# Routed expert rows added in DRAM by an indirect scatter instead of read back and added in SBUF

### What is the reference?

```python
scores = sigmoid(x @ w_router.T)
topk_w, topk_i = top_k(scores, 2)
topk_w = topk_w / topk_w.sum(-1)
comb = zeros(T, 8).at[arange(T), topk_i].add(topk_w)
expert_out = (silu(x @ wg[e].T) * (x @ wu[e].T)) @ wd[e].T      # for each e, I = 640
out = sum over e of comb[:, e] * expert_out[e]
out = out + sum over j of (silu(x @ sg[j].T) * (x @ su[j].T)) @ sd[j].T   # 2 shared experts
x = x + out                                                     # x before the norm is added back
```

### What does the change do?

The shared experts' result in `res` is stored to the output in four parts, three of them while the second shared expert is still computed and the last one after it. The slot loop's eviction multiplies each row by its routing weight, and the scatter goes to the output itself with an add in the DMA, each one after the one before has landed. For that each slot's tag holds two numbers, the token's row and its weight; the weight is turned to one value per partition by a second transpose. Slots without a token get weight 0 and a row in 128 extra rows behind the output, which are zeroed at the start. The read back, the adds and the stores at the end are taken out.

```diff
-        slot_row = nc.dram_tensor("slot_row", (SLOTS * P, 1), F32).ap()
-        chosen_y = nc.dram_tensor("chosen_y", (TOPK * TILES * P + SLOTS * P, DM), F32).ap()
+        slot_tag = nc.dram_tensor("slot_tag", (SLOTS * P, 2), F32).ap()
...
+            sp_.dma_start(out_d[TILES * P:(TILES + 1) * P, :], zero[:]).then_inc(dump_zeroed, 16)
...
+            store = lambda q: sp_.dma_start(res_dram(out_d)[:, q * CH:(q + 1) * CH, :], res[:, q * CH:(q + 1) * CH, :]).then_inc(res_stored, 16)
+            for q in range(CH - 1):
+                sp_.wait_ge(added, TILES + (q + 1) * CH)
+                store(q)
             sp_.wait_ge(rows_sent, 16 * TOPK * TILES)
-            sp_.dma_start(by_slot_tile, slot_row.rearrange("(s p) o -> s (p o)", p=P)).then_inc(rows_loaded, 16)
+            sp_.dma_start(by_slot_tile, slot_tag.rearrange("(s p) o -> s (p o)", p=P)).then_inc(rows_loaded, 16)
...
             sp_.dma_start(xs, slot_tile(slot_x, 1)).then_inc(xs_next_loaded, 16)
+            sp_.wait_ge(added, NSH * TILES)
+            store(CH - 1)
...
             sp_.wait_ge(ry_saved, 16 * SLOTS)
-            for g in range(GROUPS):
-                ts_ = slice(g * TILES // GROUPS, (g + 1) * TILES // GROUPS)
-                rows_ = chosen_y[0:TOPK * TILES * P, :].rearrange("(k t p) d -> p k t d", k=TOPK, p=P)
-                for k in range(TOPK):
-                    sp_.dma_start(picked[:, k, ts_, :], rows_[:, k, ts_, :]).then_inc(picked_loaded[g], 16)
-            for g in range(GROUPS):
...
-                sp_.dma_start(res_dram(out_d)[:, ts_, :], res[:, ts_, :]).then_inc(stored, 16)
...
         @block.gpsimd
-                    pool.indirect_dma_start(slot_row, to_slot(k, t), row_of[:, k, t:t + 1], None).then_inc(rows_sent, 16)
+                    pool.indirect_dma_start(slot_tag, to_slot(k, t), tag[:, k, t, :], None).then_inc(rows_sent, 16)
...
             def send(n):
 
+                if n:
+                    pool.wait_ge(ry_saved, 16 * n)
+                else:
+                    pool.wait_ge(res_stored, 16 * CH)
+                    pool.wait_ge(dump_zeroed, 16)
                 pool.wait_ge(ry_ready, n + 1)
-                pool.indirect_dma_start(chosen_y, bass.IndirectOffsetOnAxis(ap=slot_rows[:, n:n + 1], axis=0), ry[:], None).then_inc(ry_saved, 16)
+                pool.indirect_dma_start(out_d, bass.IndirectOffsetOnAxis(ap=slot_rows[:, n:n + 1], axis=0), ry[:], None,
+                                        bounds_check=(TILES + 1) * P - 1, compute_op=ALU.add).then_inc(ry_saved, 16)
...
-            for t in range(POOL_ADDS - 1, TILES, POOL_ADDS):
...
-                    pool.tensor_tensor(res[:, t, :], picked[:, k, t, :], res[:, t, :], ALU.add).then_inc(pool_added, 1)
...
         @block.scalar
             def result(n):
                 act.wait_ge(ry_ps, n + 1)
                 act.wait_ge(ry_saved, 16 * n)
-                act.activation(ry[:], bank[6][:, 0:DM], ACT.Copy).then_inc(ry_ready, 1)
+                act.activation(ry[:], bank[6][:, 0:DM], ACT.Identity, scale=slot_ws[:, bass.ds(n, 1)]).then_inc(ry_ready, 1)
...
         @block.vector
+            def number_pads():
+
+                dve.wait_ge(numbers_ready, 5)
+                dve.tensor_scalar(late_i[:], slot_rows[:], P - 1, None, ALU.bitwise_and).then_inc(pad_step, 1)
+                dve.wait_ge(pad_step, 2)
+                dve.tensor_copy(expert_f[:], late_i[:]).then_inc(pad_step, 1)
+                dve.wait_ge(pad_step, 3)
+                dve.tensor_scalar(no_tag[:, :, 0], expert_f[:], float(TILES * P), None, ALU.add).then_inc(pad_step, 1)
...
             dve.tensor_copy(slot_rows[:], bank[6][:, 0:SLOTS]).then_inc(rows_ready, 1)
+            dve.tensor_copy(slot_ws[:], bank[6][:, SLOTS:2 * SLOTS]).then_inc(rows_ready, 1)
...
-                    dve.scalar_tensor_tensor(res[:, t, :], picked[:, k, t, :], slot_w[:, k, t:t + 1], res[:, t, :],
-                                             ALU.mult, ALU.add).then_inc(added, 1)
...
         @block.tensor
-            pe.transpose(bank[6][:, 0:SLOTS], by_slot_tile, ident[0:SLOTS, 0:SLOTS]).then_inc(rows_ps, 1)
+            for i in range(2):
+                last = pe.transpose(bank[6][:, i * SLOTS:(i + 1) * SLOTS], by_slot_tile.rearrange("s (p o) -> s p o", o=2)[:, :, i], ident[0:SLOTS, 0:SLOTS])
+            last.then_inc(rows_ps, 1)
```

More of the change, by code:

```diff
@@ L163, in program @@
         stage = [wres[:, i, :] for i in stage_at]
-        picked = wres[:].rearrange("p e n -> p (e n)")[:, 0:TOPK * TILES * DM].rearrange("p (k t d) -> p k t d", k=TOPK, t=TILES)
         rt = rb("rt", [P, 5, TILES * NE])
@@ L175, in program @@
         slot = rb("slot", [P, 2, TOPK, TILES])
-        slot_w = rb("slot_w", [P, TOPK, TILES])
         slot_i = rb("slot_i", [P, TOPK, TILES], mybir.dt.uint32)
@@ L181, in program @@
         late_i = rb("late_i", [P, SLOTS], mybir.dt.int32)
-        row_of = rb("row_of", [P, TOPK, TILES])
-        no_row = rb("no_row", [P, SLOTS])
+        tag = rb("tag", [P, TOPK, TILES, 2])
+        no_tag = rb("no_tag", [P, SLOTS, 2])
         slot_rows = rb("slot_rows", [P, SLOTS], mybir.dt.int32)
+        slot_ws = expert_f
         xg = rb("xg", [P, SENT, DM])
-        by_slot_tile = xg[0:SLOTS, 0, 0:P]
+        by_slot_tile = xg[0:SLOTS, 0, :]
         xs = xg[:, 1, :]
@@ L249, in program @@
         w_high_ready, w_low_ready = ([sem(f"{n}_ready{i}") for i in range(DOWN1 + 1)] for n in ("w_high", "w_low"))
-        GROUPS = 8
-        POOL_ADDS = 3
         xs_next_loaded = sem("xs_next_loaded")
-        weighed, pool_added = sem("weighed"), sem("pool_added")
+        dump_zeroed, res_stored, pad_step = sem("dump_zeroed"), sem("res_stored"), sem("pad_step")
         late_loaded, counts_used, rows_filled, rows_sent, rows_loaded, rows_ps, rows_ready = (
             sem(n) for n in ("late_loaded", "counts_used", "rows_filled", "rows_sent", "rows_loaded", "rows_ps", "rows_ready"))
-        picked_loaded = [sem(f"picked_loaded{i}") for i in range(GROUPS)]
         stage_loaded = [sem(f"stage_loaded{i}") for i in range(NSH)]
-        wh_ready, wl_ready, gate_ps, up_ps, gate_ready, prod_ready, hh_ready, hl_ready, down_step, added, stored = (
-            sem(n) for n in ("wh_ready", "wl_ready", "gate_ps", "up_ps", "gate_ready", "prod_ready", "hh_ready", "hl_ready", "down_step", "added", "stored"))
+        wh_ready, wl_ready, gate_ps, up_ps, gate_ready, prod_ready, hh_ready, hl_ready, down_step, added = (
+            sem(n) for n in ("wh_ready", "wl_ready", "gate_ps", "up_ps", "gate_ready", "prod_ready", "hh_ready", "hl_ready", "down_step", "added"))
         def tile(t):
@@ L295, in ahead @@
             return (b + 1, 0) if more and c + 1 == CH else None
-        res_dram = lambda d: d.rearrange("(t p) d -> p t d", p=P)
+        res_dram = lambda d: d[0:TILES * P, :].rearrange("(t p) d -> p t d", p=P)
         block = ctx.enter_context(nc.Block())
@@ L316, in _ @@
             sp_.wait_ge(slots_zeroed, 16)
+            sp_.wait_ge(dump_zeroed, 16)
             sp_.dma_start(stage[0], experts_d[NE]).then_inc(stage_loaded[0], 16)
@@ L331, in _ @@
                     sp_.dma_start(wres[:, e, :], experts_d[e]).then_inc(late_loaded if e == early else wres_loaded, 16)
-            sp_.wait_ge(numbers_ready, 5)
-            sp_.dma_start(slot_row.rearrange("(p s) o -> p (s o)", p=P), no_row[:]).then_inc(rows_filled, 16)
+            sp_.wait_ge(pad_step, 4)
+            sp_.dma_start(slot_tag.rearrange("(p s) o -> p s o", p=P), no_tag[:]).then_inc(rows_filled, 16)
             sp_.wait_ge(wl_ready, PIECES)
@@ L356, in _ @@
             sp_.wait_ge(ry_saved, 16 * SLOTS)
-            for g in range(GROUPS):
-                ts_ = slice(g * TILES // GROUPS, (g + 1) * TILES // GROUPS)
-                rows_ = chosen_y[0:TOPK * TILES * P, :].rearrange("(k t p) d -> p k t d", k=TOPK, p=P)
-                for k in range(TOPK):
-                    sp_.dma_start(picked[:, k, ts_, :], rows_[:, k, ts_, :]).then_inc(picked_loaded[g], 16)
-            for g in range(GROUPS):
[L363 to L367, removed]
-                sp_.dma_start(res_dram(out_d)[:, ts_, :], res[:, ts_, :]).then_inc(stored, 16)
-            sp_.wait_ge(stored, 16 * GROUPS)
         @block.gpsimd
@@ L459, in _ @@
             pool.iota(tile_no[:], [[1, SLOTS]], channel_multiplier=0, allow_small_or_imprecise_dtypes=True).then_inc(numbers_ready, 1)
-            pool.iota(row_of[:], [[TILES * P, TOPK], [P, TILES]], channel_multiplier=1, allow_small_or_imprecise_dtypes=True).then_inc(numbers_ready, 1)
-            pool.iota(no_row[:], [[1, SLOTS]], base=TOPK * TILES * P, channel_multiplier=SLOTS, allow_small_or_imprecise_dtypes=True).then_inc(numbers_ready, 1)
+            pool.iota(tag[:, :, :, 0], [[0, TOPK], [P, TILES]], channel_multiplier=1, allow_small_or_imprecise_dtypes=True).then_inc(numbers_ready, 1)
+            pool.iota(slot_rows[:], [[1, SLOTS]], channel_multiplier=SLOTS).then_inc(numbers_ready, 1)
```

(21 more changed lines are left out.)

### Where does the old version spend its time?

One profiled execution on the slowest core, in us unless ns is written; L12 is line 12 of the kernel. 1 busy time (PEld: TensorE's weight loads), 2 busy tenths in 40 slices (PEclk: granted clock), 3 DMA queues, 4 the chain that ended last, 5 costly groups with the idle time before them and its releaser, 6 DMA issues.

```text
span 770.9 us, 14934 instructions
## 1 busy us (share of the span) xinstructions
PE 664.8 (86%) x4295; PEld 594.5 (77%) x4295; DVE 557.5 (72%) x897; ACT 448.7 (58%) x909; POOL 377.9 (49%) x321
## 2 busy tenths in 40 slices
PE   3979989989988869999999987899888988898830
PEld 3668878878877758788888876888888888888830
DVE  5757767767766647775333347999999999999926
ACT  3755764673584343243232236888888888888812
POOL 1023244145225310044447725878777777778724
PEclk9989989999999959999999999999999999999965
DMA  9700000000000028012247005111111101110036
GB/s 320 256 0 1 8 16 8 8 8 14 7 7 14 8 69 375 1 55 82 82 172 231 0 16 219 41 41 34 34 41 41 35 33 41 41 41 33 28 113 234
DMA packets 30677, 54.14 MB, mean 70 GB/s; under 512 B 4525, under 2 KB 26836, under 8 KB 29236
## 3 DMA queue, kind: packets, MB, share of 16 engines
q1 hardware_dynamic: 25924, 40.49, 15.2%
q0 software_dynamic: 4432, 9.33, 3.5%
q10 hardware_dynamic: 288, 3.93, 1.3%
HBM read 35.08 MB, written 18.65 MB: 70 GB/s over the span
## 4 chain that ended last, share of the span: by engine, by line
PE 56%; DVE 16%; issue 12%; ACT 6%; DVEq 4%; DMA 3%; ACTq 1%; SPq 0%; POOL 0%
PE bank L1282 14%; PE bank L1284 12%; PE bank L1283 12%; DVE x2l L1209 5%; PE bank L1403 4%; PE bank L1345 3%; DVEq L1204 3%; DVE rhl L1219 2%; PE bank L1394 2%; PE bank L1378 2%; DMA wres<-experts_dram 1%; DVE res L1275 1%; PE bank L1386 1%; ACT xc L554 1%; PE bank L1341 1%
## 5 line engine op out<-in xcount | busy, mean ns | idle before, releaser
L1209 DVE TENSOR_TENSOR x2l<-wres,x2h 128x768 fp32r<-128x768 f32 x117 | 185.8, 1614 | 12.1 <-ACT x2h L749 11.4
L484 POOL TENSOR_TENSOR x2l<-wres,x2h 128x512 fp32r<-128x512 f32 (+1 forms) x78 | 153.3, 1966 | 70.9 <-ACT x2h L749 69.9
L749 ACT ACTIVATE x2h<-wres 128x768 fp32r (+2 forms) x195 | 155.7, 840 | 2.0 <-issue 1.3
L1282 PE MATMUL bank<-x2h,xsh 128*128 128x256 f32 (+1 forms) x312 | 103.0, 330 | 28.7 <-DVE xsl L1213 28.5
L1284 PE MATMUL bank<-x2h,xsl 128*128 128x256 f32 (+1 forms) x312 | 96.0, 308 | 0.0
L1283 PE MATMUL bank<-x2l,xsh 128*128 128x256 f32 (+1 forms) x312 | 95.7, 307 | 0.0
L1282 PEld LDWEIGHTS bank<-x2h,xsh 128*128 128x128 f32 x312 | 58.6, 188 | 38.2 <-issue 35.4
L472 POOL DMA_INDIRECT slot_x<-xg,slot_i x32 | 34.3, 1072 | 86.0 <-DVE slot_i L1146 47.3
L685 ACT ACTIVATE hh<-gate 128x512 fp32r<-128x512 f32 x40 | 25.3, 632 | 76.1 <-DVE gate L1042 72.4
L577 ACT ACTIVATE seg_e<-bank,sm 128x128 f32<-128x128 f32 x128 | 36.4, 368 | 50.5 <-PE bank L1345 50.4
L1282 PE MATMUL bank<-x2h,wh 128*128 (+1 forms) x160 | 63.8, 399 | 1.9 <-DVE wl L1163 1.7
(11 more groups left out here) (237 smaller groups left out, 1864.2 us busy)
## 6 DMA issues: line engine op xcount, KB each, us to landing
wres<-experts_dram SPq DMA_DIRECT2D x8, 1920.0 KB, 13.1
slot_x<-zero SPq DMA_DIRECT2D x1, 4992.0 KB, 22.9
xg<-slot_x SPq DMA_DIRECT2D x38, 128.0 KB, 2.0
wres<-chosen_y SPq DMA_DIRECT2D x16, 256.0 KB, 5.3
wres<-experts_dram ACTq DMA_DIRECT2D x2, 1920.0 KB, 9.9
xn_d<-xn SPq DMA_DIRECT2D x16, 128.0 KB, 1.7
xg<-xn_d SPq DMA_DIRECT2D x8, 256.0 KB, 2.7
out_dram<-res SPq DMA_DIRECT2D x8, 256.0 KB, 3.6
```

Source lines behind the costliest of these rows:

```text
L484: pool.tensor_tensor(piece(w_low, i), resident(e, i), piece(w_high, i).bitcast(F32), ALU.subtract).then_inc(w_low_ready[i], 1)
L749: act.activation(piece(w_high, i), resident(e, i), ACT.Copy).then_inc(w_high_ready[i], 1)
L1209: dve.tensor_tensor(piece(w_low, i), resident(e, i), piece(w_high, i).bitcast(F32), ALU.subtract).then_inc(w_low_ready[i], 1)
L1282: pe.matmul(out, ah, bh, start=start, stop=False)
```

### How long did it take before?

| | |
|---|---|
| median of 3 runs | 769.7 us (768.44 to 771.58) |
| span of the profiled execution | 770.9 us |
| busy: PE / DVE / ACT / POOL | 664.8 / 557.5 / 448.7 / 377.9 us |
| stage 481.0 to 741.3 us (slot loop): PE / DVE / ACT / POOL busy | 232.8 / 247.8 / 213.7 / 201.4 us of 260.3 |
| stage 744.4 to 770.9 us: PE / DVE / ACT / POOL busy | 0 / 13.6 / 4.5 / 8.2 us of 26.5 |
| DMA share of the 16 engines, same two stages | 0.11 / 0.71 |
| longest piece of the chain between 450 and 482 us | 11.50 us, the last two expert loads (1920 KB each) |
| iotas on GpSimd for the numbering | 285.2 to 285.8 us |

### Did it help?

The edit cost 7.9% of the run time.

The changed kernel takes 830.5 us (median of 4 runs, 830.14 to 831.7) against 770.2 us for the kernel before (median of 4): 1.079 times the time before, 95% interval 1.077 to 1.081. It is slower by 60 us.

The account below looks back on a forecast made before the run. The prediction took a serial tail to bound the end, and VectorE and ScalarE to pace the loop: 769.7 - 26.5 + 2.7 + 1 + 1.5 + 0.6 = 749, plus 2 us for the loop, gives 751 us, range 744 to 768 us.

Parts of the forecast that it names:

- The end: After the last scatter's landing: all 26.5 us of load, add and store go, except 2.7 us; accumulating scatter adds 1 us.
- Before the loop: Costs put on the path ahead of the first scatter: 1.5 us for a store and 0.6 us for numbering.
- the store beside the expert loads: Before the loop: a quarter of the running sum (512 KB) stored beside the late expert loads adds 1.5 us.
- the numbering: Before the loop: the pad numbers and second transpose add 0.6 us.
- The loop: Over 39 slot tiles: half of each microsecond of excess landing lost, 38 times; nothing at 4 us, 17 us at 5 us.
- 1.1 us of growth is free: In the loop: next eviction starts 4.1 us after scatter issue, landing takes 3.0 us, so 1.1 us more costs nothing.
- The rival that was named: In the loop: accumulating scatter takes 6 us, costing 36 us, time about 787 us; chance of slower 0.12.

### Why was the prediction wrong?

The forecast was 751 us, faster than before; the kernel takes 830.5 us. The main cause is on GpSimd, in the loop over the 39 slot tiles: the add lengthens the indirect scatter's issue from 1.52 to 2.09 us, and this half microsecond delays the weight splits behind it (each weight is split into a high and a low part), so that in every second tile a split of VectorE runs into a large one of GpSimd and has to wait for it. A half-microsecond memset on GpSimd at the same place in the kernel before, with its plain scatter, raised the time from 770.3 to 846.8 us. With the add kept and GpSimd's large split (128x1024) let go only after VectorE's first one, the changed kernel took 774.9 us instead of 830.5.

**The end: right in kind, too large.** The prediction said that all 26.5 us behind the last landing go away but for 2.7 us, and that the last scatter lands 1 us later, so that 6.1 us (2.4 + 1 + 2.7) remain behind its issue. 9.0 us remained, against 28.9 us before: 19.9 us saved instead of 22.8. The landing was 4.3 us in the median of the loop, as expected (4, at most 5), and 3.6 us for the last scatter, where 3.4 (2.4 + 1) were counted. The term that was too small is the one behind the landing: 5.4 us instead of 2.7, in which the trace shows no work. With the add taken out, 9.7 us remained behind the last issue too. Why this stretch is longer than after a plain store stays open.

**Before the loop: no loss.** 1.5 us for the store beside the expert loads and 0.6 us for the numbering were put on the path. The chain's wait for the loads did grow, from 11.50 to 13.17 us, but the first scatter came at 480.7 us against 481.0, because that wait began 2 us earlier (at 460.2 us against 462.2). Why it did was not tested, and in the other variants of the loop the first scatter came anywhere between 479.7 and 482.4 us, so a term of 2 us can't be judged from it.

**The loop: the step that failed.** The prediction took the landing for the only thing that could cost time there: the eviction starts 4.1 us after the scatter's issue, the landing took 3.0 us, so "1.1 us of growth is free", and beyond it half of each microsecond would be lost. The landing grew by 1.3 us and cost nothing in the changed kernel: with two eviction buffers, so that no eviction waits for the scatter just issued, it took 830.1 us. The prediction had no term for the time that the scatter holds GpSimd itself, 2.09 instead of 1.52 us. It looked at where the next eviction stood and not at the instructions behind the scatter on its own engine. The small weight split (128x512) behind it ended 3.41 us after the scatter's start instead of 2.84.

**Why half a microsecond costs two.** A weight split of VectorE (128x768) that starts while one of GpSimd runs ends about 0.8 us after GpSimd's end; alone it takes 0.95 us. Before, the second of VectorE's two splits for the next tile but one started 0.60 us ahead of GpSimd's large split. In the changed kernel it starts 0.29 us behind and takes 3.11 us: 0.56 of these 0.89 us are the longer scatter, and 0.33 us come from ScalarE, whose split releases GpSimd's large one earlier in the short turn that follows a long one. So, as far as these rows show, each collision helps to bring about the next. With the add alone taken out, the loop collided in two early turns and then ran free. The Trainium skill, "SBUF — State Buffer", section "Who interferes with whom", says that a VectorE instruction with two SBUF inputs contends with a GpSimd instruction that reads SBUF, and that the order of issue decides which of the two is blocked. The trace agrees both ways: of VectorE's second split, which starts behind GpSimd's large one and ends at 615.92 us, 0.82 us after it (615.10); and of GpSimd's large split, which takes 2.60 us in the kernel before and 2.87 in the one with its large split let go later, where VectorE's has started first, and 2.40 where no split of VectorE stands in its way.

**What TensorE makes of it.** In every second turn TensorE waits 2.9 us for the split activations that VectorE makes behind that weight split, against 0.7 us before. Behind this wait its granted clock falls to 0.50 (1.2 GHz) for some microseconds, and the gate and up products of a tile take 6.46 or 5.27 us in the two turns looked at, instead of 3.67. An estimate from these numbers: a long turn loses 2.2 us (2.9 - 0.7) to the wait and 1.6 to 2.8 us to the slower products. From scatter to scatter the 18 long turns take 11.58 us on average and the 18 short ones 6.61, against 6.96 before: 18 x 4.62 - 18 x 0.35 = 77 us of the 78.6 that the loop lost. With the add kept and GpSimd's large split held back until the first or the second of VectorE's splits was done, which takes the collision away, the granted clock of the loop was 1.00 again.

**The rival that was named was the wrong one.** The prediction's way to a slower kernel was a landing of 6 us, which would hold back the eviction and give 787 us. The landing was 4.3 us, and the loss came another way and was larger.

**What the add costs by itself.** With the add taken out of the loop's scatter and all else of the change kept (the rows then overwrite the sum), the kernel took 755.5 us, 0.980 of the time before (0.977 to 0.982): about 15 us of the predicted gain of 19 are there once the scatter is plain. With the bounds check out and the add in it took 831.0 us (one run), with an issue of 2.09 us. So the longer issue is the add's. The Trainium skill, "DMA: Bandwidth & Descriptors", section "SWDGE vs HWDGE vs iDMA", says that descriptors of a GpSimd DMA are computed by its own cores, and that an accumulating DMA can only be issued there. No run here issues one from another engine; GpSimd is held for 2.09 us by each, and the queue shows 144 packets for a scatter with the add against 48 without. That the extra packets are what lengthens the issue is not shown. Even with GpSimd and VectorE put in an order that avoids the long collision, a turn takes 7.5 instead of 6.96 us, and these 21 us in 38 turns eat up the 20 us won at the end. Whether another order would bring a turn nearer to 6.96 us was not tried.

### What carries over to other kernels?

When an instruction in a tuned loop gets longer, follow it on its own engine first: write down which instructions stand behind it and what on other engines they may not overlap with, and read the slack from the distance of those starts, not from the wait on the data. Here it was 0.60 us, and a delay of 0.54 or 0.56 us was enough, so a slack that is only just larger than the delay is none. An engine with idle time in every turn (1.35 us on GpSimd) can still have next to no slack at one place. A DMA that computes must be priced by the issuing engine's time as well as by its landing, and a tail of 20 us is not worth half a microsecond in each of 39 turns.

### What did the runs show of the hardware?

- An indirect scatter of 128 rows of 1 KB with an add takes GpSimd 2.09 us in the loop (1.56 us for the last one, behind which no engine works) against 1.52 (1.00) without, lands in 4.3 against 3.0 us, and makes 144 instead of 48 packets. Without the bounds check it is 2.09 and 4.4 us (one run).
- GpSimd's small split (128x512) is recorded as 1.83 us behind the scatter with the add and 1.30 behind the plain one. Its record starts 1.58 and 1.54 us after the scatter's, so with the add, where the scatter takes 2.09 us, the two records overlap, and only the end of the second tells what the pair took. Nor can it be read there which of GpSimd's small split and VectorE's first one was issued first.
- The loss was far larger than the delay: about 0.5 us a turn on GpSimd cost 2.0 us a turn on average (74 to 79 us in 38 turns), through a wait of TensorE of 2.9 us and a granted clock of 0.50 behind it, in a pattern that repeats every second turn. Waits of 0.7 us left the granted clock of the loop at 1.00.
